# One-hot tables of the token–expert pairs made by 32 instructions with a scalar column each

## The chip, the cores and the metric

The kernel runs on one core of a Trainium2 chip. The metric is the device time of one execution in microseconds (us). Times inside the profile count from the start of its span. TensorE does the matmuls, VectorE and ScalarE the elementwise work, GpSimd some arithmetic and the indirect DMAs (gathers and scatters), SyncE issues most other DMAs.

## The reference, cut to what matters

Input `x` is 4 images of 192 channels and 16x16 pixels. The reference computes a spectral convolution (fft2, two small blockwise complex layers, irfft2, plus the input), turns the result into 4 x 256 = 1024 tokens of 192 channels, adds a 12-head attention over a layer norm, and adds a mixture of experts over a second layer norm:

```
logits = xf @ w_gate + expert_bias            # 16 experts
probs = softmax(logits); topk_p, topk_i = top_k(probs, 2)
topk_p = topk_p / sum(topk_p)
out = shared_expert(xf) + sum over the two chosen experts e of topk_p * expert_e(xf)
expert_e(x) = (silu(x @ wg[e]) * (x @ wu[e])) @ wd[e]      # 192 -> 384 -> 192
```

The kernel does not run all 16 experts on all tokens. It sorts the 2048 (token, expert) pairs by expert into slots, gathers the tokens in that order, runs each tile of 128 slots with the weights of its experts, scatters the rows back and mixes them.

## The kernel before

The program is written by hand for five engines. Each engine has its own queue, executed in the order written, and waits on named semaphores (`S["..."]`); nothing is reordered by a planner. The stages are: spectral convolution (to about 30 us), attention (to about 135 us), routing (to about 150 us), the loop over tiles of expert work (to about 235 us), and the mixing and output.

The change lies in routing. Tokens stand in 8 tiles of 128 (`NT = 8`), with 2 chosen experts each, so the pairs are 16 columns (`NT * TOPK`) over 128 partitions. In VectorE's queue:

- `top_two` (L801) finds the two experts of each token. TensorE's `rank_and_count` (L1312) and `base` (L1324) compute by matmul each pair's place among those of its expert and where the expert's slots begin.
- L896 and L898 give `slot_f`, minus or plus a constant the slot of each pair, as f32 [128, 16]. L899 to L901 split it by rounding into the tile of 128 slots in which it lies (`base_h`, L900) and its place in that tile (`part_h`, L901), both f16.
- L906 compares `first_slot_h` (f16, 32 multiples of 128, made by GpSimd in L467) with `base_h` for all 16 columns at once: the one-hot table `is_tile` [128, 16, 32]. Both inputs are broadcast views. L908 multiplies it by the pair's number `pair_id_h`, giving `id_tile`.
- L910 compares `iota_h` (f16, 0 to -127, made by GpSimd in L466) with `part_h`: the one-hot table `is_part` [128, 16, 128].
- L913 compares the ends of the experts' slot ranges with the tiles' starts (`ended`).
- L916 and L918 turn the result of the matmuls below into `slot_token`, the token that each slot holds. L921 writes the experts' numbers of the tiles, L924 and L926 the target row of each slot.

TensorE's queue around it (L1354 to L1365) is: `rank_and_count`, `base`, part of the shared expert's first layer (`shared_gate_up`, L1295 and L1299), `slot_tokens` (L1332), `tile_experts` (L1339), more of the shared expert (L1295, L1299, then `shared_down`, L1308). `slot_tokens` is 16 matmuls (L1336) that accumulate into one bank: for each column of pairs the table `is_part` (128x128) is loaded as weights and `id_tile` (128x32) streamed. The sum has, for each slot of each tile, the number of the pair that sits there.

GpSimd waits for `slot_token_ready` and then gathers the token rows of the first tiles (L507). TensorE transposes what was gathered (L1377, L1378) and the loop over tiles begins. VectorE and ScalarE copy the weights of the tiles' experts (L956, L697, L669) as soon as the experts' numbers are there.

Elsewhere in VectorE's queue are instructions that the prediction uses as yardsticks: L735 scales attention weights by a constant, L767 is a layer norm (subtract and multiply by two scalar columns), L989 and L991 mix the experts' rows (one scalar column each).

Of the kernel before, what the change touches and what calls it, by code (L numbers as in the profile page):

```python
# [9 lines left out]
F16 = mybir.dt.float16  # L10
# [3 lines left out]
ALU = mybir.AluOpType  # L14
# [7 lines left out]
NT = TOK // 128  # L22
# [17 lines left out]
E, TOPK, FF = 16, 2, 384  # L40
FC = FF // 128
TILE = 128
# [17 lines left out]
ROUND = 1.5 * 2 ** 23  # L60
# [53 lines left out]
def program(nc, a, out):  # L114
    ctx = ExitStack()
    with ctx:
# [3 lines left out]
        def sem(name):  # L120
            return ctx.enter_context(nc.semaphore(name))
# [11 lines left out]
        pair_id = table(F_PAIR, F_TILE0)  # L133
# [19 lines left out]
        def carve(cols, start=None):  # L153
            at[0] = (at[0] if start is None else start) + cols
            assert at[0] <= MAIN, at[0]
            return main[:, at[0] - cols:at[0]]
# [65 lines left out]
        is_part = carve(NT * TOPK * 64, after_o).bitcast(F16).rearrange("p (s q) -> p s q", s=NT * TOPK)  # L222
# [5 lines left out]
        expert_i = carve(64).bitcast(I32)  # L228
        used_i = carve(2).bitcast(I32)
        tile_used = carve(32)  # L230
        half_words = carve((128 + 32 + NT * TOPK) // 2).bitcast(F16)
        iota_h, first_slot_h, pair_id_h = half_words[:, 0:128], half_words[:, 128:160], half_words[:, 160:]
        spread = carve(2)
        square = carve(2)
        small = carve(NT * 4).rearrange("p (s t) -> p s t", s=4)
# [6 lines left out]
        at_slot = carve(NT * TOPK * E).rearrange("p (t k e) -> p t k e", t=NT, k=TOPK)  # L242
        slot_f = carve(NT * TOPK)
        slot_round = carve(NT * TOPK)
        part_h = carve(NT * TOPK // 2).bitcast(F16)
        base_h = carve(NT * TOPK // 2).bitcast(F16)
        over = at_slot.rearrange("p t k e -> p (t k e)")[:, 0:128]
        pair_i = carve(32).bitcast(I32)
        spare = carve(32)
        padded = carve(64).bitcast(BF16)  # L250
        ended = carve(32).bitcast(BF16)
        is_tile = carve(NT * TOPK * 16).bitcast(F16).rearrange("p (s q) -> p s q", s=NT * TOPK)
        id_tile = carve(NT * TOPK * 16).bitcast(F16).rearrange("p (s q) -> p s q", s=NT * TOPK)
        assert at[0] <= MAIN - 4 * C

# [34 lines left out]
        S = {n: sem(n) for n in names}  # L290
# [151 lines left out]
        def _(pool):  # L442
# [22 lines left out]
            pool.wait_ge(S["ld_const"], 2 * 16)  # L465
            nc.gpsimd.tensor_scalar(iota_h, iota, -1.0, None, ALU.mult).then_inc(S["tables_ready"], 1)  # L466
            nc.gpsimd.tensor_scalar(first_slot_h, iota[:, 0:32], float(TILE), None, ALU.mult).then_inc(S["tables_ready"], 1)  # L467
            nc.gpsimd.tensor_copy(pair_id_h, pair_id).then_inc(S["tables_ready"], 1)

            def store_rows(t):  # L470
                pool.dma_start(xhat_rows[128 * t:128 * t + 128, :], xhat2[:, t, :]).then_inc(S["xhat2_stored"], 16)
# [246 lines left out]
        def _(dve):  # L718
            vec = nc.vector
# [67 lines left out]
            steps = [0]  # L787

            def step(instruction):
                steps[0] += 1  # L790
                instruction.then_inc(S["route"], 1)
                dve.wait_ge(S["route"], steps[0])
# [4 lines left out]
            def put(instruction):  # L797
                steps[0] += 1
                instruction.then_inc(S["route"], 1)
# [80 lines left out]
            def shared_rows(u):  # L880
# [16 lines left out]
                                   .unsqueeze(2).broadcast_to([128, NT, TOPK, E]), ALU.mult))  # L897
            step(vec.reduce_sum(slot_f.rearrange("p (t k) -> p t k", t=NT), at_slot, AX.X))  # L898
            step(vec.tensor_scalar(slot_round, slot_f, 0.5 - TILE / 2, ROUND * TILE, ALU.add, ALU.add))  # L899
            put(vec.tensor_scalar(base_h, slot_round, ROUND * TILE, None, ALU.subtract))  # L900
            put(vec.scalar_tensor_tensor(part_h, slot_round, ROUND * TILE, slot_f, ALU.subtract, ALU.subtract))  # L901
            dve.wait_ge(S["route"], steps[0] - 1)

            pairs = NT * TOPK
            dve.wait_ge(S["tables_ready"], 3)
            step(vec.tensor_tensor(is_tile, first_slot_h.unsqueeze(1).broadcast_to([128, pairs, 32]),  # L906
                                   base_h.unsqueeze(2).broadcast_to([128, pairs, 32]), ALU.is_equal))
            vec.tensor_tensor(id_tile, is_tile, pair_id_h.unsqueeze(2).broadcast_to([128, pairs, 32]), ALU.mult).then_inc(S["id_tile_ready"], 1)  # L908
            dve.wait_ge(S["route"], steps[0])
            vec.tensor_tensor(is_part, iota_h.unsqueeze(1).broadcast_to([128, pairs, 128]),  # L910
                              part_h.unsqueeze(2).broadcast_to([128, pairs, 128]), ALU.is_equal).then_inc(S["is_part_ready"], 1)
            dve.wait_ge(S["end_done"], 1)
            vec.tensor_tensor(ended[0:E, :], bank[4][0:E, 384:448], tile_start, ALU.is_le).then_inc(S["ended_ready"], 1)  # L913
            dve.wait_ge(S["inv_done"], 1)
# [91 lines left out]
        def _(pe):  # L1006
# [19 lines left out]
            for v in range(2 * GROUPS):  # L1026
                bp, q = v // GROUPS, v % GROUPS
# [13 lines left out]
            for u, (dst, _) in enumerate(spectrum_units()):  # L1041
                pair, k = u // 3, u % 3
                pe.wait_ge(S["hid_ready"], GROUPS * (pair + 1))
                if u >= 4:
                    pe.wait_ge(S["y_ready"], u - 3)
                for q in range(GROUPS):
                    if k < 2:
                        m = (2 * pair + k) * MODES
                        last = mm(dst[:, 2 * q * GC:2 * (q + 1) * GC], hid[:, q, m:m + MA], w2[:, q, :, :], start=True, stop=True)
                    else:  # L1050
                        for bb in range(2):
                            m = (2 * pair + bb) * MODES + MA
                            for r in range(2):
                                last = mm(dst[IM * r:IM * r + MB, bb * C + q * GC:bb * C + (q + 1) * GC], hid[:, q, m:m + MB],
                                          w2[:, q, r, :], start=True, stop=True)
                last.then_inc(S["y_done"], 1)
# [273 lines left out]
                mm(bank[4][0:E, 384:448], upto, padded[0:E, 0:64], start=True, stop=True).then_inc(S["end_done"], 1)  # L1330

            def slot_tokens():  # L1332
                pe.wait_ge(S["is_part_ready"], 1)
                pe.wait_ge(S["id_tile_ready"], 1)
                for s in range(NT * TOPK):
                    last = mm(bank[5][:, 128:160], is_part[:, s, :], id_tile[:, s, :], start=(s == 0), stop=(s == NT * TOPK - 1))  # L1336
                last.then_inc(S["inv_done"], 1)

# [20 lines left out]
            pe.wait_ge(S["hid_s_ready"], 2)  # L1359
            shared_gate_up(FC, range(0, 1))  # L1360
            slot_tokens()
            tile_experts()
            shared_gate_up(FC, range(1, 2))
# [123 lines left out]
```

## Time and profile before

| | us |
|---|---|
| median of 3 runs | 255.41 (255.06 to 255.61) |
| the profiled execution, its own time | 255.66 |
| its span, first to last instruction | 253.9 |
| granted TensorE clock over the span | 0.975 of full |

| engine | busy us | share of the span | instructions |
|---|---|---|---|
| TensorE, matmuls | 232.0 | 91% | 2010 |
| TensorE, weight loads | 149.0 | 59% | 2010 |
| VectorE | 148.3 | 58% | 327 |
| ScalarE | 117.5 | 46% | 210 |
| GpSimd | 73.6 | 29% | 117 |

The busy share is an average over stages. In routing, short steps of several engines follow each other, and what counts is who waits for whom: the chain of waits and the timeline show that. A row of the timeline has the start, the length, the engine, the line, the operation, its shapes (partitions x elements) and how many instructions were merged (x16); in brackets the idle time of the engine before it and what ended it. Lengths of merged rows run from the first start to the last end, and neighbours on one engine can overlap.

### The profile page before, as it was taken

Reading aid. Unit: us, or ns where it says so; the run is one execution under the profiler, and the core shown is the slowest. Engines: PE = TensorE matmul, PEld = TensorE weight load, DVE = VectorE, ACT = ScalarE, POOL = GpSimd, SP = SyncE. Lnnn points to the kernel's source line nnn. Section 1 sums busy time; section 2 is a strip of 40 time slices with the busy share of each in tenths; the row PEclk is TensorE's granted clock in tenths of the full one; section 3 lists DMA queues with packets and bytes.
Section 4 is the critical chain, followed back from the end, with each engine's and each line's share of the span. In section 5 each row is a group of like instructions: output and inputs, shape, how many; then the busy total and the mean of one; then the engine's idle time right before and its main releaser. Section 6 shows DMA issues by size and latency. Waiting matters only on the chain.

```text
span 253.9 us, 5846 instructions
## 1 busy us (share of the span) xinstructions
PE 232.0 (91%) x2010; PEld 149.0 (59%) x2010; DVE 148.3 (58%) x327; ACT 117.5 (46%) x210; POOL 73.6 (29%) x117
## 2 busy tenths in 40 slices
PE   2999997799999999989799899999999999998972
PEld 2989874556575676656376465546555555544371
DVE  0219578566677677675246776566556565656183
ACT  0353146345535544633314625565756566565313
POOL 8000024000004503502601033455566555651100
PEclk9999999999999999998589999999999999999998
DMA  7935779999930100000360001112121111120254
GB/s 187 243 90 140 234 227 335 363 263 256 248 77 3 34 0 3 32 3 1 115 198 31 0 20 45 42 38 63 32 61 48 46 46 46 49 59 18 84 182 124
DMA packets 25044, 25.92 MB, mean 102 GB/s; under 512 B 5758, under 2 KB 23742, under 8 KB 25022
## 3 DMA queue, kind: packets, MB, share of 16 engines
q1 hardware_dynamic: 20894, 20.44, 28.7%
q0 software_dynamic: 2304, 4.72, 6.5%
q10 hardware_dynamic: 1824, 0.47, 1.0%
q8 instruction: 13, 0.21, 0.4%
q14 instruction: 9, 0.07, 0.1%
HBM read 22.18 MB, written 3.44 MB: 101 GB/s over the span
## 4 chain that ended last, share of the span: by engine, by line
PE 76%; DVE 8%; issue 4%; ACT 4%; DMA 3%; POOL 2%; ACTq 2%; DVEq 0%; POOLq 0%
PE bank L1418 9%; PE grid L1390 8%; PE grid L1174 8%; PE grid L1397 5%; PE bank L1113 4%; PE bank L1188 4%; PE bank L1206 4%; PE bank L1069 3%; PE grid L1295 3%; PE bank L1406 3%; PE bank L1116 2%; PE grid L1021 2%; PE grid L1149 2%; PE grid L1299 2%; PE bank L1159 2%
## 5 line engine op out<-in xcount | busy, mean ns | idle before, releaser
L778 DVE TENSOR_REDUCE main<-grid 128x4 f32<-128x1024 f32 x24 | 29.3, 1224 | 20.5 <-PE grid L1149 20.5
L669 ACT ACTIVATE main<-down_all 128x576 f32 x42 | 28.6, 685 | 25.0 <-PE bank L1418 22.1
L956 DVE COPY main<-main 128x1152 f32 x41 | 31.4, 767 | 14.4 <-issue 12.3
L638 ACT ACTIVATE main<-grid 128x1024 f32<-128x1024 f32 x24 | 24.5, 1023 | 29.8 <-PE grid L1174 29.8
L507 POOL DMA_INDIRECT main<-xhat_rows,main x21 | 24.3, 1156 | 25.2 <-DVE main L918 13.2
L1390 PE MATMUL grid<-main 128*64 128x384 f32 x160 | 29.7, 488 | 0.3 <-DVE main L940 0.3
L515 POOL DMA_INDIRECT pair_rows<-main x19 | 20.8, 1095 | 29.9 <-DVE main L946 29.9
L1174 PE MATMUL grid<-main 32*128 32x256 f32 x192 | 27.8, 413 | 1.2 <-ACT main L638 1.2
L1149 PE MATMUL grid<-main 32*128 32x256 f32 x192 | 26.2, 400 | 1.1 <-ACT main L596 1.1
L1418 PEld LDWEIGHTS bank<-main 128*64 128x64 f32 x228 | 16.1, 136 | 13.6 <-ACT main L669 10.2
L1418 PE MATMUL bank<-main 128*64 128x192 f32 x228 | 22.7, 333 | 1.3 <-ACT main L681 1.3
L1174 PEld LDWEIGHTS grid<-main 32*128 32x128 f32 x192 | 16.8, 189 | 7.7 <-issue 5.9
L940 DVE TENSOR_TENSOR main<-main,grid 128x384 f32<-128x384 f32 x20 | 11.1, 555 | 14.8 <-ACT main L675 11.2
L484 POOL TENSOR_SCALAR main<-main 128x2 f32<-128x2 f32 x3 | 0.7, 221 | 63.1 <-DVE main L760 63.1
L1397 PE MATMUL grid<-main 64*64 64x384 f32 x160 | 17.5, 508 | 0.0
L1390 PEld LDWEIGHTS grid<-main 128*64 128x64 f32 x160 | 12.7, 137 | 7.8 <-issue 3.9
L1149 PEld LDWEIGHTS grid<-main 32*128 32x128 f32 x192 | 16.0, 184 | 1.7 <-ACT main L596 1.5
L1188 PE MATMUL bank<-main 128*32 128x256 f32 x192 | 14.6, 426 | 0.4 <-ACT main L638 0.4
L1113 PE MATMUL bank<-main 128*128 128x256 f32 x48 | 13.5, 404 | 0.4 <-ACT main L588 0.3
L596 ACT ACTIVATE main<-bank,qk_bias 128x256 f32<-128x256 f32 x24 | 9.9, 470 | 7.7 <-PE bank L1116 7.7
L1406 PEld LDWEIGHTS bank<-cf,main 128*128 128x128 f32 x57 | 5.9, 141 | 11.4 <-issue 8.4
L463 POOL TENSOR_TENSOR tok_b<-tok,bproj_all 128x1536 f32<-128x1536 f32 x1 | 3.4, 3422 | 30.8 <-ACT tok L580 30.8
(186 smaller groups left out, 389.3 us busy)
## 6 DMA issues: line engine op xcount, KB each, us to landing
down_all<-wd SPq DMA_DIRECT2D x16, 288.0 KB, 5.3
main<-wg SPq DMA_DIRECT2D x16, 192.0 KB, 4.3
main<-wu SPq DMA_DIRECT2D x16, 192.0 KB, 4.4
main<-wg SPq DMA_DIRECT2D x16, 96.0 KB, 4.3
main<-wu SPq DMA_DIRECT2D x16, 96.0 KB, 4.3
main<-pair_rows SPq DMA_DIRECT2D x8, 192.0 KB, 4.1
main<-x SPq DMA_DIRECT2D x1, 768.0 KB, 6.2
xhat_rows<-main POOLq DMA_DIRECT2D x8, 96.0 KB, 2.1
```

The lines of the kernel that those rows point to most:

```text
L507: pool.indirect_dma_start(xg[:, t % 2, :], None, xhat_rows, bass.IndirectOffsetOnAxis(ap=slot_token[:, t:t + 1].bitcast(U32), axis=0)).the ...
L638: act.activation(probs[:, quad % 2, 2 * (n % 2):2 * (n % 2) + 2, :, :].rearrange("p h k n -> p h (k n)"), grid[:, score_banks(n), :], ACT. ...
L669: act.activation(w_dn[:, p, h, :], dn_e(expert(t, h)), ACT.Copy).then_inc(S["w_dn_ready"], 1)
L778: vec.tensor_reduce(negmax[:, g % QUADS, :, col:col + 33:32].rearrange("p q h -> p h q"), grid[:, max_banks(n), :].rearrange("p h (q n) -> ...
L956: vec.tensor_copy(w_gu[:, p, h, :], gu_e(expert(t, h))).then_inc(S["w_gu_ready"], 1)
L1113: mm(dst[part], w_qk[:, part, cols], xT[:, b, part, :], start=True, stop=False)
L1149: last = mm(grid[:, max_banks(n).start + h, qh * N:qh * N + N], qk_sb[rows, g % (2 * QUADS), 0, 128 * qh:128 * qh + 128], qk_sb[rows, g % ...
L1174: last = mm(grid[:, score_banks(n).start + h, kh * N:kh * N + N], qk_sb[rows, g % (2 * QUADS), 1, 128 * kh:128 * kh + 128], q_shifted[rows ...
L1188: last = mm(bank[6][32 * h:32 * h + 32, 0:N], v_sb[:, b % 2, kh, QUAD * j + h, :], probs[:, s, h, kh, :], start=(kh == 0), stop=(kh == 1))
L1390: mm(bank[2 * m + p][HALF * h:HALF * h + HALF, 0:FF], xgT[:, p, m, HALF * h:HALF * h + HALF], w_gu[:, p, h, m * FF:(m + 1) * FF], start=Tr ...
L1397: last = mm(bank[2 * m + p][HALF * h:HALF * h + HALF, 0:FF], xgT[rows, p, 1 - m, HALF * h:HALF * h + HALF], w_gu[rows, p, h, 2 * FF:], sta ...
L1418: last = mm(bank[6][HALF * h:HALF * h + HALF, 0:C], hiddenT[:, 128 * f + HALF * h:128 * f + HALF * h + HALF], w_dn[:, p, h, f * C:(f + 1) ...
```

## The change

`is_tile`, its helper `pair_id_h` and the f16 columns go. `base_s` and `part_s` are f32. Each of the 16 columns of pairs gets an instruction of its own for `id_tile` (compare with one scalar column, multiply by another) and one for `is_part` (compare with a scalar column), each with its own semaphore increment. TensorE waits for all 16 of `id_tile`, then for `is_part` one table at a time. GpSimd no longer makes `pair_id_h`.

```
-            nc.gpsimd.tensor_copy(pair_id_h, pair_id).then_inc(S["tables_ready"], 1)
...
-            put(vec.tensor_scalar(base_h, slot_round, ROUND * TILE, None, ALU.subtract))
-            put(vec.scalar_tensor_tensor(part_h, slot_round, ROUND * TILE, slot_f, ALU.subtract, ALU.subtract))
-            dve.wait_ge(S["route"], steps[0] - 1)
-
-            pairs = NT * TOPK
-            dve.wait_ge(S["tables_ready"], 3)
-            step(vec.tensor_tensor(is_tile, first_slot_h.unsqueeze(1).broadcast_to([128, pairs, 32]),
-                                   base_h.unsqueeze(2).broadcast_to([128, pairs, 32]), ALU.is_equal))
-            vec.tensor_tensor(id_tile, is_tile, pair_id_h.unsqueeze(2).broadcast_to([128, pairs, 32]), ALU.mult).then_inc(S["id_tile_ready"], 1)
+            put(vec.tensor_scalar(base_s, slot_round, ROUND * TILE, None, ALU.subtract))
+            put(vec.scalar_tensor_tensor(part_s, slot_round, ROUND * TILE, slot_f, ALU.subtract, ALU.subtract))
             dve.wait_ge(S["route"], steps[0])
-            vec.tensor_tensor(is_part, iota_h.unsqueeze(1).broadcast_to([128, pairs, 128]),
-                              part_h.unsqueeze(2).broadcast_to([128, pairs, 128]), ALU.is_equal).then_inc(S["is_part_ready"], 1)
+
+            dve.wait_ge(S["tables_ready"], 2)
+            for s in range(NT * TOPK):
+                vec.tensor_scalar(id_tile[:, s, :], first_slot_h, base_s[:, s:s + 1], pair_id[:, s:s + 1], ALU.is_equal, ALU.mult).then_inc(S["id_tile_ready"], 1)
+            for s in range(NT * TOPK):
+                vec.tensor_scalar(is_part[:, s, :], iota_h, part_s[:, s:s + 1], None, ALU.is_equal).then_inc(S["is_part_ready"], 1)
...
             def slot_tokens():
-                pe.wait_ge(S["is_part_ready"], 1)
-                pe.wait_ge(S["id_tile_ready"], 1)
+                pe.wait_ge(S["id_tile_ready"], NT * TOPK)
                 for s in range(NT * TOPK):
+                    pe.wait_ge(S["is_part_ready"], s + 1)
                     last = mm(bank[5][:, 128:160], is_part[:, s, :], id_tile[:, s, :], start=(s == 0), stop=(s == NT * TOPK - 1))
```

## Rows read from the trace of the kernel before

**Rows 1.** The page, the chain that ended last, shares of the span by engine.
```profile
PE 76%; DVE 8%; issue 4%; ACT 4%; DMA 3%; POOL 2%; ACTq 2%; DVEq 0%; POOLq 0%
```
**Rows 2.** The chain of waits in order of time: start us, us, what.
```profile
144.80 2.21 DVE main L910
...
147.06 0.58 PE bank L1336 x16
...
148.93 2.89 DMA main<-xhat_rows,main
```
**Rows 3.** Timeline of VectorE, the tables and the steps behind them.
```profile
143.26 0.17 DVE L901 SCALAR_TENSOR_TENSOR main<-main 128x16 f16<-128x16 f32 x1
143.38 0.69 DVE L906 TENSOR_TENSOR main<-main 128x512 f16<-128x512 f16 x1
...
144.72 2.28 DVE L910 TENSOR_TENSOR main<-main 128x2048 f16<-128x2048 f16 x1
...
147.66 0.19 DVE L916 TENSOR_SCALAR main<-bank 128x32 int32<-128x32 f32 x1 [0.54 <-PE bank L1336]
...
148.71 0.23 DVE L924 TENSOR_SCALAR main<-bank,cf 128x32 f32<-128x32 f32 x1
```
**Rows 4.** Timeline of TensorE's matmuls, 146 to 152 us.
```profile
146.10 0.70 PE L1299 MATMUL grid<-main,shared_gu 64*128 64x256 f32 x4
147.06 0.57 PE L1336 MATMUL bank<-main 128*128 128x32 f16 x16 [0.26 <-DVE main L910]
...
149.36 2.22 PE L1308 MATMUL bank<-shared_dn,main 128*128 128x192 f32 x12
151.95 0.30 PE L1377 MATMUL bank<-cf,main 128*128 128x128 f32 x1 [0.37 <-DMA main<-xhat_rows,main]
```
**Rows 5.** Timeline of VectorE in narrow windows: one instruction alone, then a pair.
```profile
18.81 0.26 DVE L735 TENSOR_SCALAR main<-main 128x192 f32<-128x192 f32 x1 [3.32 <-DMA v_bias<-b_qkv]
...
18.81 0.43 DVE L735 TENSOR_SCALAR main<-main 128x192 f32<-128x192 f32 x2 [3.32 <-DMA v_bias<-b_qkv]
...
133.95 0.38 DVE L767 TENSOR_SCALAR main<-tok,main 128x192 f32<-128x192 f32 x1
...
133.95 0.67 DVE L767 TENSOR_SCALAR main<-tok,main 128x192 f32<-128x192 f32 x2
```
**Rows 6.** VectorE's groups, shapes apart: xcount | busy us, mean ns | idle before.
```profile
L735 DVE TENSOR_SCALAR main<-main 128x192 f32<-128x192 f32 x2 | 0.4, 257 | 3.3 <-DMA v_bias<-b_qkv 3.3
...
L899 DVE TENSOR_SCALAR main<-main 128x16 f32<-128x16 f32 x1 | 0.2, 175 | 0.0
```
**Rows 7.** Timeline of VectorE at the end, one scalar column per instruction.
```profile
242.91 0.42 DVE L991 SCALAR_TENSOR_TENSOR tok_b<-main,tok 128x192 f32<-128x192 f32 x1
243.25 0.41 DVE L989 SCALAR_TENSOR_TENSOR tok<-main,tok_b 128x192 f32<-128x192 f32 x1
```
**Rows 8.** Timelines of GpSimd and VectorE, 36 to 41 us.
```profile
36.55 3.42 POOL L463 TENSOR_TENSOR tok_b<-tok,bproj_all 128x1536 f32<-128x1536 f32 x1 [30.81 <-ACT tok L580]
...
38.18 1.91 DVE L767 TENSOR_SCALAR main<-tok,main 128x192 f32<-128x192 f32 x1
...
40.76 0.25 POOL L468 CAST main<-cf 128x16 f16<-128x16 f32 x1
```
**Rows 9.** Busy time by window (PEclk: granted clock), then three rows of TensorE's timeline.
```profile
116.00:120.00 4.00, 3.64 (x33) 2.46 (x36) 2.76 (x20) 1.79 (x2) 1.18 (x6) 0.81 0.00 2
120.00:124.00 4.00, 3.23 (x20) 1.38 (x12) 1.53 (x5) 0.88 (x2) 3.23 (x11) 0.50 0.00 0
...
128.00:132.00 4.00, 4.00 (x23) 3.63 (x23) 1.23 (x5) 0.00 (x0) 0.00 (x0) 0.91 0.73 220
...
111.17 1.07 PE L1188 MATMUL bank<-main 128*32 128x256 f32 x16
...
119.29 1.93 PE L1188 MATMUL bank<-main 128*32 128x256 f32 x16 [0.36 <-ACT main L638]
...
141.79 0.23 PE L1328 MATMUL bank<-cb,main 16*128 16x128 bf16 x1 [0.91 <-DVE main L893]
```

More of the change, by code:

```diff
@@ L230, in program @@
         tile_used = carve(32)
-        half_words = carve((128 + 32 + NT * TOPK) // 2).bitcast(F16)
-        iota_h, first_slot_h, pair_id_h = half_words[:, 0:128], half_words[:, 128:160], half_words[:, 160:]
+        half_words = carve((128 + 32) // 2).bitcast(F16)
+        iota_h, first_slot_h = half_words[:, 0:128], half_words[:, 128:160]
         spread = carve(2)
@@ L244, in program @@
         slot_round = carve(NT * TOPK)
-        part_h = carve(NT * TOPK // 2).bitcast(F16)
-        base_h = carve(NT * TOPK // 2).bitcast(F16)
+        part_s = carve(NT * TOPK)
+        base_s = carve(NT * TOPK)
         over = at_slot.rearrange("p t k e -> p (t k e)")[:, 0:128]
@@ L251, in program @@
         ended = carve(32).bitcast(BF16)
-        is_tile = carve(NT * TOPK * 16).bitcast(F16).rearrange("p (s q) -> p s q", s=NT * TOPK)
         id_tile = carve(NT * TOPK * 16).bitcast(F16).rearrange("p (s q) -> p s q", s=NT * TOPK)
```

## Prediction, made before the changed kernel was run

> **What bounds the kernel now.** I read the chain of waits first, for the stretch in which the pairs get their slots. It is one unbroken line: the three table instructions on VectorE, then the 16 matmuls, then two small VectorE steps, then GpSimd's gather of token rows, then TensorE's transposes [rows 2]. TensorE holds 76% of the whole chain [rows 1], yet in these 5 us it waits. The timeline gives the hand-over points. VectorE's L906 starts at 143.38, L910 at 144.72 and takes 2.28, so it ends at 147.00; L916, which reads the matmuls' sum, starts at 147.66 [rows 3]. TensorE has been free since 146.80 (146.10 + 0.70), starts the 16 matmuls at 147.06 after 0.26 of waiting for L910, and they take 0.57 [rows 4]. So what the change does to the time between L901 and L916 counts in full, with one floor: TensorE can't begin before 146.80.
>
> Is there slack behind L916 that would soak up a delay? TensorE's remaining shared work is queued behind the 16 matmuls and ends at 151.58 (149.36 + 2.22), and the first transpose starts at 151.95, 0.37 after [rows 4]. But that work is behind `slot_tokens` in TensorE's order, so it moves by the same amount as the gather. The expert numbers (L921), on which ScalarE's first weight copy waits, hang on a matmul behind the 16 too. I find nothing in the stretch that stays in place while the rest moves: a delay at L916 of D costs D.
>
> **The change, part by part.**
>
> *The start.* The first new instruction reads `base_s` and needs the wait for L901 as well, since both are now waited for together. L901 starts at 143.26 and takes 0.17 [rows 3]; with the 0.03 that such a wait adds, the first table instruction starts at 143.46, 0.08 later than L906 does today.
>
> *What one instruction costs when many stand in a row.* What counts is the step from start to start, not the recorded time, since neighbours overlap. Nothing in the trace is a 16-bit instruction with scalar columns, so I build it from three rows.
> (1) A tensor-scalar with constants: two of 128x192 span 0.43, one alone 0.26, so the step is 0.17 [rows 5]. The element rate: 128x192 takes 257 ns, 128x16 takes 175, so 82/176 = 0.47 ns per f32 element [rows 6], about half of the 1.04 that tensor-tensor needs ((2284 - 693)/1536, from L910 and L906 [rows 3]). Taking 0.5, 192 elements are 0.10 and the fixed part of a step is 0.07.
> (2) The same shape with two scalar columns (L767): two span 0.67, one alone 0.38, step 0.29 [rows 5]; without the 0.10 of elements 0.19 is fixed. Two columns cost 0.12, so 0.06 each.
> (3) One column: L991 to the next L989 is 0.34 (242.91 to 243.25) [rows 7]; less 192 x 1.04 = 0.20 leaves 0.14 fixed, again 0.07 + 0.07. L924, with one column, takes 0.23 where L916, the same shape without, takes 0.19 [rows 3].
> Could L767 run at one element per cycle, with columns almost free? Then its step of 0.29 would be 0.20 + 0.09. Against it: (3) finds the price of a column without it, and one L767 took 1.91 while GpSimd's L463 ran from 36.55 to 39.97 [rows 8], which none of the one-per-cycle instructions beside it did; it uses something the two share. GpSimd does no arithmetic from 134 to 148.9, so that collision isn't due here.
>
> *The elements in 16 bit.* Unknown from both sides: at most the 1.04 ns of L910, at least nothing. The nearest row by kind of operation is L735's 0.5 ns for 4 bytes; if bytes set the pace, 2 bytes are 0.26. I take 0.26: 0.01 for 32 elements, 0.03 for 128.
>
> *The sum.* An `id_tile` instruction (two columns, 32 elements): 0.19 + 0.01 = 0.20 (bounds 0.19 to 0.23). An `is_part` instruction (one column, 128 elements): 0.135 + 0.033 = 0.167 (bounds 0.13 to 0.27). 16 x 0.20 = 3.20; 15 x 0.167 = 2.50; the last one to its end, 0.24 (like L924). 143.46 + 3.20 + 2.50 + 0.24 = 149.40, where L910 ends at 147.00 now. The three broadcast instructions took 3.62; the 32 take 5.94, although they stream fewer elements (2560 for 3072) and faster: 32 x some 0.16 of fixed cost is 5.2 of it.
>
> *The matmuls, one table at a time.* Today L910's end to L916's start is 0.66. In the changed kernel 15 of the 16 matmuls run while later tables are made: the first may go at 143.46 + 3.20 + 0.24 = 146.90, when TensorE has just become free, and each then waits for its table. Only the last is left: 0.05 to notice, 0.18 for a matmul (176 ns each in the line's record; 16 in 0.57 means 0.025 a step) and 0.03 for VectorE, 0.26. The gain is 0.40; if every wait costs TensorE more than I think it still has 0.167 per table, so nothing piles up. `ended` (L913) runs on VectorE inside that 0.26. L916 starts at 149.66: D = +2.0. If the single waits bought nothing, D would be +2.4.
>
> *Free edits.* GpSimd loses a 0.25 cast at 40.76 [rows 8], 100 us before anyone reads it, on an engine that then waits for VectorE's statistics: nothing. The f32 in place of f16 columns is 16 elements each: nothing.
>
> **Two rules of the Trainium skill stand against this sum.** Rows first: L735's step is 0.17 and L767's 0.29 for one shape [rows 5]. The page "VectorE: DVE Perf Modes", section "The TRN2 errata — SBUF-src ops pay a fixed extra latency per instruction", charges 58 cycles of 0.96 GHz plus elements over rate whatever the scalars are; that is 0.16 for both, which agrees with L735 and not with L767. By that rule the 32 would be done before TensorE is free, which is rival A below. Rows again: L910 made 2048 16-bit elements in 2.28 [rows 3]. The same page, section "The perf-mode tier table", has 16-bit tensor-tensor at 1.22 for that and 16-bit tensor-scalar at four elements per cycle; the first does not agree with L910, whose inputs are broadcast, and no row of this case shows the second. With it the sum is the +2.0 above; with two per cycle it would be 0.5 more.
>
> **Rivals.**
>
> *A: scalar columns cost nothing in a short instruction, or their reading hides behind the neighbour.* Steps 0.07 + 0.01 and 0.07 + 0.03: the tables end at 143.46 + 1.28 + 1.50 + 0.2 = 146.4. TensorE, free at 146.80, then becomes the bound; 0.57 and 0.03 behind it L916 starts at 147.40: 0.26 earlier, 255.15. It ends on the other side once the mean step of the 32 is under 0.12 (then the last table ends before 147.40). For it: the two-column rows are long instructions, in f32. Against it: three different rows show the column's price. More than 0.26 isn't to be had.
>
> *B: 16-bit elements at one per cycle*, as in L910. Steps 0.22 and 0.27: 143.46 + 3.52 + 4.05 + 0.3 = 151.3, L916 at 151.6, D = +3.9, 259.3. For it: all 16-bit rows of the trace ran so. Against: those had broadcast inputs, these are contiguous. At two per cycle, in between, +2.7.
>
> *C: TensorE's clock falls.* It was granted 0.81, 0.50, 0.50 and 0.91 of full from 116 to 132 (the third window is like the second) [rows 9], about 4 x 1.28/0.5 = 10.2 us at the lower of its two levels, 1.2 GHz; before that it had waited and run matmuls with few columns. The 16 matmuls of L1188 took 1.07 at the upper level and 1.93 at the lower [rows 9], so each us there loses 0.45. In the changed kernel TensorE has little to do from 146.80 to 149.6, only 32-column matmuls spaced by 0.167. A fall of 3 us just behind would lose 1.3 less some of the 0.37 before the transposes, D = +3.2; one of 10 us as seen, +6.1 (261.5). Against: the wait of 0.91 before 141.79 [rows 9] left the clock at full, and the hole here is filled in part.
>
> **How the numbers follow.** The profiled execution took 255.66 (span 253.9), so it would become 257.66; the median of the runs is 255.41, 0.25 below, and gives 257.4. What a measurement can tell from no change is 0.2%, 0.51 us. Chances: forecast (D from 1.4 to 2.8, with B's middle case in it) 0.57; A 0.12; something between, columns half hidden (D 0.2 to 1.4), 0.08; B 0.09; C 0.14. Faster by over 0.2% would need more than A's floor gives: 0.02. Within 0.2%: A and a little of the middle, 0.12. Slower: 0.86. The likeliest case alone spans 256.8 to 258.2; the range leaves out A and the long form of C: 255.6 to 259.7.
>
> **What would show it.** The steps of the 32 in the new timeline: 0.20 for two columns, 0.17 for one; 0.08 and 0.10 would be A, 0.22 and 0.27 B. L916 at 149.7 with the last matmul some 0.2 before it; if the matmuls instead lie in one block at the end, the single waits did nothing. The gather's issue 1.27 behind L916 as now, TensorE's shared down at 151.4, and everything behind it shifted by one constant; if the shift shrinks on the way, there was slack I didn't see. Granted clock 1.00 from 147 to 160, else C. The prediction falls if the tables take under 4.5 us or over 7.

## The result, and the profile after

The changed kernel takes 258.51 us in the median of 4 runs (255.63 to 259.24), the kernel before 255.24 in 4 runs; the ratio is 1.0123 with a 95% interval of 1.0077 to 1.0169. That is 3.1 us slower by the ratio (3.3 between the medians), inside the forecast range (255.6 to 259.7) and on the forecast side, but 1.1 above the predicted 257.4. The profiled execution took 258.36 (span 256.3) against 255.66 (span 253.9): +2.7, the span +2.4.

The page's chain that ended last, shares by engine, answers to [rows 1]:

```profile
PE 82%; DVE 8%; ACT 3%; POOL 2%; issue 2%; DMA 2%
```

Four rows of the chain of waits answer to [rows 2] (start us, us, what):

```profile
142.94 3.27 DVE main L904 x16
...
146.51 2.56 PE bank L1331 x16
...
149.20 2.00 PE grid L1290 x4
...
152.36 3.52 PE bank L1303 x12
```

The gather is gone from this stretch of the chain. TensorE's own work (L1290, L1294, L1303) now ends last in front of the first transposes, because it runs at about half pace (below). The timeline of the changed kernel answers to [rows 3, 4]; L899 is the old L901, L904 the 16 `id_tile` and L906 the 16 `is_part` instructions, L911 the old L916, L1331 the 16 matmuls, L1401 the first tile's transposes (L1406 before):

```profile
142.74 0.17 DVE L899 SCALAR_TENSOR_TENSOR main<-main 128x16 f32<-128x16 f32 x1
142.94 3.27 DVE L904 TENSOR_SCALAR main<-main,cf 128x32 f16<-128x32 f16 x16
...
145.58 0.70 PE L1294 MATMUL grid<-main,shared_gu 64*128 64x256 f32 x4
146.12 2.67 DVE L906 TENSOR_SCALAR main<-main 128x128 f16<-128x128 f16 x16
...
146.51 2.56 PE L1331 MATMUL bank<-main 128*128 128x32 f16 x16 [0.23 <-DVE main L906]
...
149.10 0.19 DVE L911 TENSOR_SCALAR main<-bank 128x32 int32<-128x32 f32 x1 [0.17 <-PE bank L1331]
149.13 2.07 PE L1290 MATMUL grid<-main,shared_gu 128*128 128x256 f32 x4
...
161.88 0.55 PE L1401 MATMUL bank<-cf,main 128*128 128x128 f32 x3
```

The tables take 146.12 + 2.67 - 142.94 = 5.85 us. The step is 0.20 for an `id_tile` instruction (146.12 - 142.94 = 3.18 for 16) and 0.16 for an `is_part` one. I call *the place* the time from the start of L899 (L901) to L911 (L916): 4.40 before [rows 3], 6.36 here, +1.96. The 16 matmuls stretch beside the tables, and L911 starts 0.17 after VectorE has run out of other work.

Behind the place something else happens. L1290's four matmuls take 2.07, where the same four (L1295) took 1.13 before. The row of the kernel before, then windows (us, then busy time and count of PE, PEld, DVE, ACT, POOL; PEclk, the granted clock; DMA share; GB/s), three of the changed kernel and two of the kernel before:

```profile
147.67 1.13 PE L1295 MATMUL grid<-main,shared_gu 128*128 128x256 f32 x4
```
```profile
144.00:149.00 5.00, 4.78 (x29) 2.54 (x25) 4.93 (x29) 0.60 (x1) 0.00 (x0) 0.93 0.00 0
149.00:152.00 3.00, 3.00 (x10) 1.75 (x9) 1.84 (x9) 1.16 (x1) 1.34 (x2) 0.50 0.00 0
152.00:156.00 4.00, 4.00 (x17) 3.69 (x16) 1.31 (x5) 0.60 (x1) 0.95 (x1) 0.61 0.21 49
```
```profile
149.00:152.00 3.00, 2.63 (x17) 2.03 (x16) 1.87 (x9) 1.65 (x2) 2.21 (x2) 1.00 0.14 33
152.00:156.00 4.00, 4.00 (x28) 2.86 (x32) 3.05 (x5) 1.55 (x4) 2.46 (x2) 1.00 0.19 53
```

A window's time at the lower level is 2 x (1 - granted clock) x its length. In the changed kernel that is about 0.7 + 3.0 + 3.1 = 6.8 us; before, the clock was 1.00 there. This is rival C. From L911 to the first tile's L1401 it takes 12.78, before 10.49 (158.15 - 147.66, with the first row of the next fence): +2.29. So at the first tile the changed kernel is 4.25 behind, not 2.4.

Part of that comes back in the expert loop. TensorE's timeline before, the transposes of tiles 0, 3 and 4 and a late group:

```profile
158.15 0.55 PE L1406 MATMUL bank<-cf,main 128*128 128x128 f32 x3
...
169.90 0.55 PE L1406 MATMUL bank<-cf,main 128*128 128x128 f32 x3
...
171.87 1.20 PE L1418 MATMUL bank<-main 128*64 128x192 f32 x12 [0.40 <-ACT main L681]
...
174.29 0.55 PE L1406 MATMUL bank<-cf,main 128*128 128x128 f32 x3
```

The step from tile 3 to tile 4 is 4.39 where 3.98 to 4.01 is the rule; four tiles of this one execution, every fourth, have such a stall (4.27 to 4.39), and from the first tile to the end it takes 1.33 more. The changed kernel's profile has no such stall. With its start of L899 0.52 earlier (142.74 against 143.26), the account of the span closes: 1.96 + 2.29 - 1.33 - 0.52 = 2.40. Neither of the last two terms belongs to the change: the stall is looked at in e9 below, and the start differs as much between executions of one kernel (143.26 and 144.30 in two of the kernel before, 142.74 and 143.65 in two of the changed one).

### The profile page after: what moved, and what is told of

It is laid out like the page before. It is cut to its first block, busy times and chain, and to the rows that moved or that the text cites. A ratio compares the mean times of both kernels' runs of the same rounds, so it can differ in the third digit from the quotient of the medians.

```text
span 256.3 us, 5874 instructions
## 1 busy us (share of the span) xinstructions
PE 235.6 (92%) x2010; PEld 152.1 (59%) x2010; DVE 151.2 (59%) x356; ACT 118.0 (46%) x210; POOL 75.1 (29%) x116
## 4 chain that ended last, share of the span: by engine, by line
PE 82%; DVE 8%; ACT 3%; POOL 2%; issue 2%; DMA 2%
PE grid L1385 10%; PE bank L1413 8%; PE grid L1169 8%; PE grid L1392 6%; PE bank L1108 4%; PE bank L1183 4%; PE grid L1290 4%; PE bank L1401 4%; PE bank L1201 4%; PE bank L1064 3%; PE bank L1111 2%; PE grid L1016 2%; PE grid L1144 2%; PE grid L1294 2%; PE bank L1303 2%
## 5 line engine op out<-in xcount | busy, mean ns | idle before, releaser
L951 DVE COPY main<-main 128x1152 f32 x41 | 31.6, 783 | 15.3 <-issue 13.7
L505 POOL DMA_INDIRECT main<-xhat_rows,main x21 | 26.0, 1239 | 31.0 <-PE bank L1373 15.5
L1401 PEld LDWEIGHTS bank<-cf,main 128*128 128x128 f32 x57 | 5.9, 141 | 11.4 <-issue 10.8
```

What stands on the lines that cost most here:

```text
L505: pool.indirect_dma_start(xg[:, t % 2, :], None, xhat_rows, bass.IndirectOffsetOnAxis(ap=slot_token[:, t:t + 1].bitcast(U32), axis=0)).the ...
L951: vec.tensor_copy(w_gu[:, p, h, :], gu_e(expert(t, h))).then_inc(S["w_gu_ready"], 1)
```

## Experiments

Theory P: the tables cost 2.0 at the place by the steps of the scalar-column instructions, and the hole they open on TensorE lets its clock fall, which costs the rest. Rival R: the clock comes and goes as in any kernel, and the tables or the spaced matmuls cost everything. "Lower-level time" below is 2 x (1 - mean granted clock) x span, for each timed run; it adds up every stretch of the run at the lower level, wherever it lies. The profiles have, besides the stretch in question, 10.2 us of it in the attention (6.8 in the changed kernel's first profile) and 0.5 to 4.1 at the end. Means are over timed runs of one batch; e0, e1, e2 and e5 were timed together with 11 runs of the kernel before (mean 254.8), e3, e4, e7 and e8 with another 23 and e10 and e11 with a further 23 (mean 254.5 in each).

**e0_again: the changed kernel, unaltered.**

> The changed kernel once more, unaltered, beside the others of this batch. Theory P (the pace of the scalar-column instructions costs 2.0 us, and TensorE's lower clock behind the hole of 2.3 us costs the rest of the 3.1): about 258.5 in the middle, the runs spread over 255.5 to 259.5 with the granted clock, 0.963 to 0.973 mean; each us at the lower level is worth about 0.45 us. Rival R (clock stretches come and go alike in every kernel, the whole +3.1 is the tables): time does not follow the mean clock of the run.

Ratio 1.0135 (1.0095 to 1.0175). Its profile repeats the first: 6.37 at the place, 13.00 from there to the first tile, 6.8 us at the lower level between. The 10 timed runs (these and the result's) have 13.7 to 19.0 us of lower-level time; of the 57 runs of the kernel before, 55 have 8.1 to 12.1, one 16.8 and one 17.2. So all ten lie above nearly all runs of the kernel before, though a total doesn't say where the clock fell. The two with the least, 13.7, take 255.63 and 256.19; the other eight take 258.2 to 259.2. That fits P, but time does not follow the total strictly: two runs of e5 with 14.4 take 258.3 and 258.5.

**e1_filled and e8_half_filled: matmuls that fill the hole.**

```
+            def fill_hole(count):
+                for i in range(count):
+                    mm(bank[0][:, :], shared_gu[:, 128 * i:128 * i + 128], x2T[:, 0:2, 0, :], start=True, stop=True)
             def slot_tokens():
+                fill_hole(4)                          # e8: fill_hole(2)
                 pe.wait_ge(S["id_tile_ready"], NT * TOPK)
```

> The changed kernel with four f32 matmuls of 512 columns into a free bank put ahead of the 16 (about 1.75 us of TensorE's hole, their result is not used). P: the tables end where they did, L916-equivalent still 6.3 to 6.4 us behind the start of the part_s instruction; no clock fall between 149 and 160; 257.0 to 257.5 against 258.5 for e0_again. R, or that the clock does not depend on this hole: same time as e0_again within 0.3, same low stretches. If the filler is late: up to +0.4 on both.

The size was wrong by two: four of these matmuls take 3.70, not 1.75, so the place became 7.61 and the mean missed the expected 257.0 to 257.5. Even so it was 258.07 against 258.33 for e0_again, with the clock at 1.00 behind the hole in the profile and 10.46 from the slot step to the first tile: 1.2 later at the place, and no later at the end.

> The filled kernel with two filler matmuls in place of four (an f32 matmul of 512 columns took 0.93 us, so four of them overran the hole by 1.4 us; two take 1.85). Theory P (tables +2.0, clock fall behind the hole +2.3 from slot step to first tile, a stall pattern in the expert loop worth 1.4 that each run has or has not): part_s instruction to slot_token step 6.4 us as in the changed kernel, granted clock 1.00 from 149 to 160, slot_token step to first tile 10.5 and not 12.8; runs at about 255.9 without the loop's stalls and 257.3 with them, against 258.3 for the changed kernel without them. Rival R (the clock has nothing to do with the hole): 12.8 and 258.3.

Timeline of e8 (L1329 the filler, L1336 the 16 matmuls, L911 the slot step, L1406 the first tile):

```profile
142.86 0.17 DVE L899 SCALAR_TENSOR_TENSOR main<-main 128x16 f32<-128x16 f32 x1
...
146.34 1.98 PE L1329 MATMUL grid<-main,shared_gu 128*128 128x512 f32 x4
148.16 1.02 PE L1336 MATMUL bank<-main 128*128 128x32 f16 x16
...
149.22 0.19 DVE L911 TENSOR_SCALAR main<-bank 128x32 int32<-128x32 f32 x1 [0.16 <-PE bank L1336]
...
159.70 0.55 PE L1406 MATMUL bank<-cf,main 128*128 128x128 f32 x3
```

Its window behind the slot step, where the changed kernel had a clock of 0.50:

```profile
149.00:152.00 3.00, 3.00 (x18) 2.22 (x18) 1.89 (x10) 1.29 (x2) 1.23 (x2) 1.00 0.00 0
```

The place is 6.36, as in the changed kernel. The clock stays at full, L911 to the first tile is 10.48 in place of 12.78, and the mean of the runs is 256.55: with 2 us more of TensorE work 1.8 below the changed kernel's 258.33 (of another batch; 1.6 by the two ratios to the kernel before), and 2.0 above the kernel before (ratio 1.0073, 1.0046 to 1.0100). Work that nobody uses makes the kernel faster. R is refuted, and what stays, +2.0, is the predicted sum.

**e2_delay: the same delay without a scalar column.** The kernel before with one more broadcast table instruction:

```
+            step(vec.tensor_tensor(is_part[:, 0:14, :], iota_h.unsqueeze(1).broadcast_to([128, 14, 128]),
+                                   part_h[:, 0:14].unsqueeze(2).broadcast_to([128, 14, 128]), ALU.is_equal))
             vec.tensor_tensor(is_part, ...
```

> The kernel before with one more broadcast table instruction (14 of the 16 columns, 1792 elements, waited for, its output written again by the real one): VectorE 1.97 us later by a means that has no scalar column, TensorE's hole 2.2 us and empty. P: L916 4.40 + 2.0 = 6.4 us behind L901, time as e0_again (258 to 259), low clock behind the hole. A rival by which the 16 spaced matmuls (and not the hole) make the clock fall: 257.2 and clock 1.00 behind the hole.

Its timeline:

```profile
143.90 0.17 DVE L901 SCALAR_TENSOR_TENSOR main<-main 128x16 f16<-128x16 f32 x1
...
149.76 0.59 PE L1338 MATMUL bank<-main 128*128 128x32 f16 x16 [2.31 <-DVE main L912]
...
150.39 0.19 DVE L918 TENSOR_SCALAR main<-bank 128x32 int32<-128x32 f32 x1 [0.56 <-PE bank L1338]
```

Its windows:

```profile
148.00:152.00 4.00, 2.24 (x21) 1.74 (x21) 3.35 (x9) 0.11 (x1) 0.34 (x1) 0.75 0.00 0
152.00:156.00 4.00, 4.00 (x22) 2.96 (x21) 1.76 (x7) 1.66 (x3) 1.94 (x2) 0.82 0.20 49
```

The place is 6.49. TensorE waits 2.31, then the clock falls here too, for about 0.25 x 4/0.5 + 0.18 x 4/0.5 = 3.4 us. That is half the length of the changed kernel's fall, and it costs less: the first tile starts at 161.75, 11.36 behind the slot step (10.49 with the clock at full, 12.78 and 13.00 in the changed kernel). Mean 258.19, ratio 1.0135 (1.0105 to 1.0165), as the changed kernel's mean. So a hole is enough to bring the clock down, without scalar columns and without spaced matmuls.

**e5_one_wait: one wait for all 16 tables.**

```
-                for s in range(NT * TOPK):
-                    pe.wait_ge(S["is_part_ready"], s + 1)
+                pe.wait_ge(S["is_part_ready"], NT * TOPK)
+                for s in range(NT * TOPK):
```

> The changed kernel with one wait for all 16 is_part tables in place of 16 single ones. By the prediction's sum the single waits are worth 0.40: the step from the part_s instruction to the slot_token step is 6.36 + 0.35 = 6.7 us, the time 0.3 to 0.4 above e0_again. If single waits cost TensorE as much as they bring: no difference. P adds that the hole is now empty, so a clock fall at least as often.

Its timeline:

```profile
142.98 0.17 DVE L899 SCALAR_TENSOR_TENSOR main<-main 128x16 f32<-128x16 f32 x1
...
149.21 0.59 PE L1331 MATMUL bank<-main 128*128 128x32 f16 x16 [2.68 <-DVE main L906]
...
149.83 0.19 DVE L911 TENSOR_SCALAR main<-bank 128x32 int32<-128x32 f32 x1 [0.67 <-PE bank L1331]
```

The place is 6.85: the single waits bring 0.49, more than the 0.40 of the sum. The mean is 258.62 against 258.33, the right way, but 5 runs that spread over 0.8 us and 6 that spread over 3.0 can't tell 0.3. In its empty hole the clock falls for 6.8 us, as long as in the changed kernel.

**e3_id_only and e4_part_only: each half of the change alone.** In e3 `is_part` is again one broadcast instruction with one wait; in e4 `is_tile` and `id_tile` are again broadcast, and only `is_part` has a scalar column and single waits.

> Only id_tile by 16 instructions with two scalar columns; is_part by one broadcast instruction, one wait. By the steps measured in the changed kernel (0.199 and 0.163): 0.04 wait + 16 x 0.199 + 2.28 + 0.66 = 6.2 us from the part instruction to the slot_token step (before: 4.40, changed: 6.36), so +1.8 at the place. Hole on TensorE 2.1 us and empty: P expects the clock fall too, 257.5 to 258.3. If the is_part singles were the culprit: under 255.5.

VectorE's timeline of e3:

```profile
143.25 0.17 DVE L900 SCALAR_TENSOR_TENSOR main<-main 128x16 f16<-128x16 f32 x1
...
149.70 0.19 DVE L913 TENSOR_SCALAR main<-bank 128x32 int32<-128x32 f32 x1 [0.66 <-PE bank L1333]
```

The place is 6.45 (my sum left out the 0.17 of the instruction it starts with), ratio 1.0124 (1.0095 to 1.0154): this half carries the loss. TensorE waits 2.28 and the clock falls for 3.4 us, as in e2; the first tile comes 11.25 behind the slot step.

> Only is_part by 16 instructions with one scalar column, matmuls waiting for each singly; is_tile and id_tile by broadcast instructions as before. 0.17 + 0.69 + 0.61 for the start and id_tile, 15 x 0.163 + 0.24 for is_part, 0.26 behind it: 4.4 us at the place, as before (4.40). No hole to speak of, no clock fall behind it: time of the kernel before within 0.4, 254.8 to 255.4. A rival by which many small instructions or the spaced matmuls cost something more than their steps: 256 or over.

VectorE's timeline of e4:

```profile
142.76 0.17 DVE L901 SCALAR_TENSOR_TENSOR main<-main 128x16 f32<-128x16 f32 x1
...
144.21 2.69 DVE L911 TENSOR_SCALAR main<-main 128x128 f16<-128x128 f16 x16
...
147.19 0.19 DVE L916 TENSOR_SCALAR main<-bank 128x32 int32<-128x32 f32 x1 [0.17 <-PE bank L1336]
```

The place is 4.43. The 16 instructions take 0.4 more than L910's 2.28, and the single waits give it back. Ratio 1.0020 (0.9996 to 1.0044): no difference that can be told.

Taken together: in the five profiles with a hole of 2.3 to 2.7 us and little or nothing in it (the changed kernel twice, e2, e3, e5) the clock falls behind it each time, for 6.8 us in three and 3.4 in two (e6, below, falls too). In the eight with no such hole, or with 512-column matmuls in it (the kernel before twice, e1, e4, e7, e8, e10, e11), it is at full from 132 to 249 us each time. What decides between 3.4 and 6.8 stays open.

**e6_prices: a list of prices.** The changed kernel with groups of 16-bit instructions behind the slot step; the added work makes its own time meaningless.

```
+            group(4, lambda i: vec.tensor_scalar(is_part[:, i, :], iota_h, 3.0, 1.0, ALU.is_equal, ALU.mult))
+            group(4, lambda i: vec.tensor_scalar(is_part[:, 4 + i, :], iota_h, base_col, pair_col, ALU.is_equal, ALU.mult))
...
+            group(2, lambda i: vec.tensor_tensor(is_part[:, 4 + 4 * i:8 + 4 * i, :], is_part[:, 0:4, :], iota_h.unsqueeze(1).broadcast_to([128, 4, 128]), ALU.is_equal))
```

> The changed kernel with nine groups of extra 16-bit VectorE instructions behind the slot_token step, into tables no longer needed, to read their steps from start to start; its own time means nothing. By the prediction's model (fixed 0.07, 0.06 per scalar column, elements at the 16-bit tensor-scalar pace): constants, 128 elements 0.10; two columns, 128 elements 0.22 to 0.23; constants, 32 elements 0.08; one column, 32 elements 0.14. By rival A (columns free) the second and fourth would be 0.10 and 0.08. Tensor-tensor of 128 contiguous elements: 0.20 at one element per cycle, 0.14 at two; with an input broadcast along the row 0.20; 512 contiguous elements 0.60 or 0.33; with the second input repeated per row of 128, 0.33 if only the innermost stride matters. Tensor-scalar of 512 elements: 0.20 at four per cycle, 0.34 at two.

Its timeline, one group a row (constants 128; two columns 128; one column 32; tensor-tensor contiguous; with an input repeated along the row; tensor-scalar 512; tensor-tensor 512 contiguous; with an input repeated per row of 128):

```profile
149.69 0.49 DVE L921 TENSOR_SCALAR main<-main 128x128 f16<-128x128 f16 x4
150.22 0.98 DVE L922 TENSOR_SCALAR main<-main,cf 128x128 f16<-128x128 f16 x4
...
151.78 0.69 DVE L924 TENSOR_SCALAR main<-main 128x32 f16<-128x32 f16 x4
152.51 0.63 DVE L925 TENSOR_TENSOR main<-main 128x128 f16<-128x128 f16 x4
153.18 0.90 DVE L926 TENSOR_TENSOR main<-main 128x128 f16<-128x128 f16 x4
154.11 0.50 DVE L927 TENSOR_SCALAR main<-main 128x512 f16<-128x512 f16 x2
154.64 0.76 DVE L928 TENSOR_TENSOR main<-main 128x512 f16<-128x512 f16 x2
155.43 0.76 DVE L929 TENSOR_TENSOR main<-main 128x512 f16<-128x512 f16 x2
```

A group's length less one instruction, over the number of steps: constants, 128 elements (0.49 - 0.19)/3 = 0.10; two columns (0.98 - 0.31)/3 = 0.22. Two columns cost 0.12, as the prediction had it. One column with 32 elements has (0.69 - 0.23)/3 = 0.15, where 0.14 was expected. Tensor-scalar with 512 elements has a step of 0.50 - 0.29 = 0.21, so 0.11 for 384 more elements, 0.28 ns each: about four per cycle of the 1.04 ns that L910 needed for one. Tensor-tensor has 0.34 for 512 elements when both inputs have an innermost step of one element, also if one of them repeats from row to row (L929). Only repetition along the row, as `part_h` in L910, makes it 0.20 per 128 in place of 0.14 (L926 against L925).

**e9_before: is the loop's stall a property of the kernel?**

> The kernel before, profiled again. Its first profile shows four steps of the expert loop of 4.27 to 4.39 us where 3.98 is the rule; the changed kernel and all experiments show none of them. If the stalls belong to single runs and not to the kernel, this profile may lack them: slot_token step to end 104.9 instead of 106.2, place 4.40 and slot_token to first tile 10.49 as before. If they belong to the kernel, 106.2 again.

TensorE's timeline of this second execution of the kernel before, tiles 3 and 4:

```profile
170.96 0.55 PE L1406 MATMUL bank<-cf,main 128*128 128x128 f32 x3
...
174.97 0.55 PE L1406 MATMUL bank<-cf,main 128*128 128x128 f32 x3
```

Here tile 3 to tile 4 is 4.01 and slot step to end 104.75: this execution of the kernel before has no stall. It belongs to single executions. So one profile of each kernel showed a gain of 1.3 in the loop that the change never made. What sets it off stays open. In the stalled execution both VectorE and ScalarE take up the end of L1418 some 0.4 later than here, and TensorE then waits 0.40 for ScalarE's L681; I tried nothing that tells why.

**e7_pieces, e10_twos, e11_twos_early: is there a better kernel?** e7 makes the broadcast `is_part` in three pieces of 8, 6 and 2 columns with a wait each. e10 uses L929's finding: the pair columns are stored twice side by side, so that the input that repeats along the row is read in twos with an innermost step of one element.

```
+            put(vec.scalar_tensor_tensor(part_h, twice(slot_round), ROUND * TILE, twice(slot_f), ALU.subtract, ALU.subtract))
...
+            vec.tensor_tensor(halves_of(is_part), in_twos(iota_h), along(part_h, 128), ALU.is_equal).then_inc(S["is_part_ready"], 1)
```

Here `part_h` is [128, 16, 2], `along` views it as [128, 16, 64, 2] with step zero in the third place, and `in_twos` and `halves_of` cut the rows of the other operands into 64 twos. e11 is e10 with `slot_tokens` and `tile_experts` ahead of one block of the shared expert (1.76 us) on TensorE.

> The kernel before with the broadcast is_part made in three pieces of 8, 6 and 2 columns, matmuls waiting per piece: the idea of the single waits without scalar columns. Two more fixed parts of 0.07 against 0.37 of matmuls that now run beside the tables: 4.17 us at the place against 4.40, so 0.2 faster there; the run would be 0.2 below the kernel before, which is less than a comparison can tell if the loop's stall pattern (1.4) or the clock differs between runs.

> The kernel before with the pair columns stored twice side by side (base_h, part_h, pair_id_h as [128, 16, 2]), so that the three broadcast instructions read both inputs with an innermost step of one element. The price list run showed tensor-tensor at 0.52 ns per 16-bit element when both inputs have that step and 1.04 when one repeats along the row. Tables then take 0.34 + 0.34 + 1.15 + waits = 1.9 us in place of 3.62 and end at about 145.2, before TensorE is free at 146.80: TensorE becomes the bound, place 4.40 - 0.26 = 4.14 us, time 0.2 to 0.3 below before. If an innermost run of only two elements is too short for the fast pace: tables 3.6 as before, place 4.4.

> e10 and slot_tokens and tile_experts moved ahead of one block of the shared expert (1.76 us of TensorE work) in TensorE's queue. Tables end at 145.2, TensorE is free at 145.1: place 2.7 us in place of 4.40, slot_token step 1.7 us earlier. But TensorE's work between there and the first tile stays: it waited 0.26 and 0.37 there, so at most 0.63 can be gained; slot_token step to first tile 10.49 + 1.1 = 11.6; 0.5 to 0.6 below the kernel before, 253.9 in the mean. By a reading in which the chain through the gather is the bound: 1.7 below.

Timeline of e10, the three tables, the block in front of the matmuls and the slot step:

```profile
143.20 0.18 DVE L910 SCALAR_TENSOR_TENSOR main<-main 128x32 f16<-128x32 f32 x1
143.32 0.43 DVE L917 TENSOR_TENSOR main<-main 128x512 f16<-128x512 f16 x1
143.78 0.42 DVE L918 TENSOR_TENSOR main<-main 128x512 f16<-128x512 f16 x1
...
144.12 1.22 DVE L920 TENSOR_TENSOR main<-main 128x2048 f16<-128x2048 f16 x1
...
146.04 0.70 PE L1308 MATMUL grid<-main,shared_gu 64*128 64x256 f32 x4
...
147.28 0.19 DVE L925 TENSOR_SCALAR main<-bank 128x32 int32<-128x32 f32 x1 [1.81 <-PE bank L1345]
```

The work of the old L910 (L920 here) takes 1.22 in place of 2.28 and all tables 2.02 in place of 3.62, so a run of two elements is enough. The place shrinks by 0.32 only, to 4.08, because TensorE is the bound, as rival A's floor said. e7's place is 4.19, e11's 2.81, but e11's next stretch grows to 11.62: from the place's start to the first tile it is 14.43 against 14.89 before, 0.46 gained. Over whole runs none can be told from the kernel before: e7 0.9984 (0.9962 to 1.0006), e10 1.0000 (0.9976 to 1.0023), e11 0.9993 (0.9968 to 1.0018), 12 runs each; the runs of any of these kernels spread over 2 us or more.

## Why the prediction was right, and where it was wrong

*The start.* Predicted 0.08 later than L906; measured 142.94 - 142.74 = 0.20 behind the start of L899 against 0.12 before. Right.

*The steps.* 0.20 and 0.167 predicted, 0.20 and 0.163 measured; the whole of the tables 5.94 against 5.85. Building the price from three rows, one without a column, one with two, one with one, held to 0.1 us over 32 instructions, and e6 shows the price of the columns by itself. The guess that bytes set the pace of 16-bit elements gave 0.26 ns, and e6 has 0.28; no run tests the guess's reason.

The page "VectorE: DVE Perf Modes" of the Trainium skill, section "The perf-mode tier table", gives 16-bit tensor-scalar four elements per cycle and tensor-tensor two. e6 agrees: 0.28 ns for an element more in L927, (0.34 - 0.14)/384 = 0.52 in L928. L910 took 1.04. The same page of the Trainium skill, section "What auto-detection actually checks", makes the faster pace of two-input instructions depend on a step of one element in every tensor. `part_h`'s broadcast breaks that, and L926 (0.20) against L925 (0.14) agrees.

*Rival A, columns for nothing.* Refuted: two columns cost 0.12 in a short instruction too. Its floor, that TensorE is free only at 146.80, was right, and e10 met it from the other side.

*The single waits.* Predicted 0.40, measured 0.49 (e5).

*No slack behind the slot step.* Right: in e8, with the clock at full, the first tile comes 1.95 later for 1.96 at the place.

*Rival C.* Here the prediction failed. Its mechanism and price were on paper (+3.2 for 3 us of lower clock, +6.1 for 10), its sign that would tell was named, and the measured case lies between: 6.8 us in the profile, 4.25 at the first tile. But it got a chance of 0.14, and the clock fell in both profiles of the changed kernel. The step that failed is the pair of reasons set against it: that a wait of 0.91 had left the clock at full, and that "the hole here is filled in part". The hole is 2.6 us long and not 0.91, and the 16 small matmuls in it changed nothing: with them (changed kernel) and without them (e5) the clock falls for 6.8 us, while 2 us of 512-column matmuls keep it up (e8). The likeliest case should have been the tables plus a fall, 258.6 by the prediction's own price for 3 us of it, and the clock-at-full case the rival.

*The size.* e8 separates the terms over whole runs: +2.0 from the tables, and 258.33 - 256.55 = 1.8 from the clock (2.29 and 2.51 in the two profiles). The forecast's own case, D from 1.4 to 2.8 with the clock at full, did not come true. The direction rests on the tables and was no luck; that 258.51 lies inside the range is luck in part, since the range held only because it took in the short form of C.

*What the prediction did not see at all* is the loop's stall in the very profile it read: steps of 4.27 to 4.39 every fourth tile. That cost nothing here, but a forecast for the loop would have built on it.

## What to carry to other kernels

A delay in front of TensorE can cost twice, as holes of 2.3 to 2.7 us did here: its own length, and the lower clock behind it. So price the hole, not only the delay, and put useful matmuls into it if the queue has any (only unused ones were tried here). An instruction of 32 to 128 elements is nearly all fixed cost, and each scalar column adds 0.06 us to it; before a broadcast instruction is split up, see whether its repeated input can be stored in twos and read with an innermost step of one element. And compare more than one execution before a difference in a loop is put down to a change elsewhere.

## What the runs showed of the hardware that I had not expected

- Filler matmuls nobody reads (2 us) made the changed kernel 1.6 to 1.8 us faster in the mean (e8).
- 16 matmuls of 32 columns, spaced by 0.16 us over 2.6 us, did not keep the clock up, although the busy row shows TensorE at 4.78 of 5.00 in that window: each has a record of 0.18 to 0.21, so records that start 0.16 apart leave no gap, although the same 16 took 0.57 in all in the kernel before.
- 16-bit tensor-tensor keeps its faster pace (0.52 ns for each element) with an innermost run of only two elements: 1.22 us for 2048 where L910 took 2.28.
- The expert loop has a stalled and an unstalled form in executions of the same kernel, 1.3 us apart.
